# Flamingo block on eight cores: one exponential for a pair of heads, score matmuls interleaved over four row groups, and a fourth weight block split with casting transfers

## The chip, the cores and the metric

The kernel runs on all eight cores of one Trainium2 chip. Each core does one of the eight sequences of the batch, with no traffic between cores. The metric is the device time in microseconds of the slowest core; lower is better.

## The reference, cut to what matters

```python
def _L0_xattn_ref(qkv, y):                      # per sequence: qkv and y are 128 x 256
    q = qkv.reshape(bs * 16, 8, length)         # 16 heads of 8 channels; k = v = y
    weight = einsum('bct,bcs->bts', q * scale, k * scale)
    weight = softmax(weight.astype(float32), axis=-1)
    a = einsum('bts,bcs->bct', weight, v)
x = x + tanh(g_xattn[0]) * xattn(layernorm(x), ctx)
x = x + tanh(g_ffn[0]) * ffn(layernorm(x))
# ffn: a shared expert of 352 and eight routed experts of 176 hidden columns,
#      router: softmax, the best 2 of 4 groups, the best 2 experts,
#      silu(h @ gate.T) * (h @ up.T) @ down.T, summed with the router's weights
```

On each core, attention is between 256 query and 256 key positions for 16 heads of 8 channels, and the feed-forward part is 128 tokens by 256 features through 1760 hidden columns.

## The kernel before, in words

The program is written out by hand for each engine, in order, with semaphores. `SPLIT`, `BLOCKS` (352, 480, 416, 256 and 256 hidden columns) and `RING` (3) are set near line 50.

**Attention** works on pairs of heads, `PAIRS` = 8. Scores are computed with fp32r operands that carry a high and a low part, so K is 32 rows for a head; the four heads of a group sit in four 32-row groups of TensorE. For a pair p:

- `score` (line 600) makes both heads' scores in `S[p % 2]`, two PSUM banks.
- VectorE's `maxima` (from line 426) reduces them to the negated row maxima (L428), and splits these in a high and a low part in `mxs` (L434, L436; semaphore `m_lo`).
- `shift(p)` on TensorE (from line 603) copies the pair's queries through an identity into the bank `shifted` (L608), runs some idle matmuls (`busy`, L574, a 128x256 matmul of zeros into a bank nobody reads) for p < 3, and adds the maxima as two more rows (L613; `m_t`). ScalarE's `shifted_queries` copies the result to `qm` (L352; `m_done`).
- `first_head(p)` and `second_head(p)` compute the scores again, transposed and with the maximum taken off, by `less_maximum` (L619), in `ST[0]` for the even and `ST[1]` for the odd head. `first_head` interleaves the scores of pair p+3 among its own. Each of them waits for the exponential that frees its bank.
- ScalarE's `exponentials(h)` (L356) writes one head's `probs`, 128 x 512 values, one instruction for a head (two halves for the last).
- `values(g, c)` (L666) multiplies four heads' probabilities with the values `vt`, in fp32 and in four column groups; it is issued from p = 2 on, one step in each pair's turn. It needs `vt_set`, which GpSimd gives at L300.
- `attention_copy` moves the product of a group of four heads out of PSUM, group 0 and 3 on ScalarE (L348), 1 and 2 on VectorE (L424); `turn` (L675) transposes it.

The order on TensorE for pair p is `first_head(p)`, `second_head(p)`, `shift(p+1)`, `values`; on ScalarE it is the even head's exponential, `qm` of pair p+1, the odd head's exponential.

After the last pair come the means (L716, L721), the remaining `values` and `turn`, the transposes of x1 (L735) and the **feed-forward part**: `gate_up(j)` (L758) for five blocks. For j < `SPLIT` the weights are in a high and a low part and the product is three fp32r matmuls for each half of the features (`cT_hi` with `wgu_hi`, `cT_hi` with `wgu_lo`, `cT_lo` with `wgu_hi`); the others are plain fp32. Then `act_turn` (L773) and `down` (L783), the output on VectorE (L568) and its DMA.

**GpSimd** makes the parts: for each of the three blocks and for gate and up, `split` casts to `wgu_hi` (L305) and subtracts to `wgu_lo` (L307). Ahead of that on its queue stand the small operations up to `identr` (L297) and `vt` (L300); behind it stands the reciprocal root of the second layer norm (L314), which the router and all tanh operations wait for.

**Transfers** are issued by SP in this order: x, constants, yT (`vtok`), xT, the five weight blocks (L268) and `wd` (L269). ScalarE issues y and the gates.

Of the kernel before, what the change touches and what calls it, by code (L numbers as in the profile page):

```python
# [13 lines left out]
ALU = mybir.AluOpType  # L14
# [65 lines left out]

SPLIT = 3


def flamingo_kernel(nc, x, y, xT, yT, gates_in_dram, wgu_dram, wd_dram, consts, out):
    with ExitStack() as ctx:
# [83 lines left out]
        S = [ps(f"S{n}", [128, 2, TC * L]) for n in range(2)]  # L169
        ST = [ps(f"ST{n}", [128, TC, L]) for n in range(2)]  # L170
        AV = ps("AV", [128, 2, L])
# [55 lines left out]
        tokens_of = (slice(0, 96), slice(96, 128))  # L227
        means = (S[1][:, 1, tokens_of[0]], ST[0][:, 0, tokens_of[1]])
        x1_bank = MR[:, 0, :]
# [45 lines left out]
        def _(pool):  # L275
# [20 lines left out]
            pool.wait_ge(const_in, 16)  # L296
            pool.tensor_scalar(identr[:, :], ident, 1.0, 1.0, ALU.mult, ALU.mult).then_inc(identr_set, 1)  # L297
            pool.wait_ge(v_in, 16)
            pool.wait_ge(gates_done, 1)
            pool.tensor_scalar(vt[:, :, :, 0:CH], vtok[:, :, :].rearrange("p c (h d) -> p c h d", d=CH),  # L300
                               tg[:, 0:1], 1.0, ALU.mult, ALU.mult).then_inc(vt_set, 1)

            def split(j, up):
                c = part_columns(j, up)
                pool.tensor_scalar(wgu_hi[:, c], wgu[:, c], 1.0, 1.0, ALU.mult, ALU.mult).then_inc(w_high[j], 1)  # L305
                pool.wait_ge(w_high[j], up + 1)
                pool.tensor_tensor(wgu_lo[:, c], wgu[:, c], wgu_hi[:, c].bitcast(F32), ALU.subtract).then_inc(w_low[j], 1)  # L307

            for j in range(SPLIT):
                pool.wait_ge(w_in[j], 16)  # L310
                for up in range(2):
                    split(j, up)
            pool.wait_ge(f_ve, 1)
# [3 lines left out]
        def _(act):  # L317
# [35 lines left out]

            def exponentials(h, c=slice(0, TC)):
                act.wait_ge(st_mm, h + 1)
                act.activation(probs[:, h, c, :], ST[h % 2][:, c, :], ACT.Exp).then_inc(exp_done, 1)  # L356

            shifted_queries(0)
            for p in range(PAIRS):
                exponentials(2 * p)  # L360
                if p + 1 < PAIRS:
                    shifted_queries(p + 1)
                    exponentials(2 * p + 1)
                else:
                    for c in range(TC):
                        exponentials(2 * p + 1, slice(c, c + 1))
                if p == 3:
                    attention_copy(0)
            attention_copy(GROUPS - 1)
# [29 lines left out]
        def _(dve):  # L399
# [40 lines left out]
            for p in range(PAIRS):  # L440
                maxima(p)
            attention_copy(1)
            attention_copy(2)
# [127 lines left out]
        def _(pe):  # L571
# [31 lines left out]
            def shift(p):  # L603
                if p:
                    pe.wait_ge(m_done, p)
                else:
                    pe.wait_ge(identr_set, 1)
                pe.matmul(shifted, identr[:, :], qs[:, p // 2, :], start=True, stop=False)  # L608
                if p < 3:
                    busy(4, AV[:, 1, :])  # L610
                pe.wait_ge(m_lo, p + 1)
                for c in range(TC):
                    mm = pe.matmul(shifted[:, 128 * c:128 * c + 128], mxs[:, p % 2, c, :], identr[:, :],  # L613
                                   start=False, stop=(c == TC - 1))
                mm.then_inc(m_t, 1)

            def less_maximum(h, c):
                g, r = h // 4, rows(h % 4)
                return pe.matmul(ST[h % 2][:, c, :], ks[r, g, 128 * c:128 * c + 128], qm[r, g, :], start=True, stop=True)  # L619

            def first_head(p):

                ahead = p + 3
                pe.wait_ge(m_done, p + 1)
                if p:
                    pe.wait_ge(exp_done, 2 * p - 1)
                else:
                    pe.wait_ge(qs_ready[2], 1)
                if ahead < PAIRS:
                    g, i = ahead // 2, 2 * (ahead % 2)  # L630
# [4 lines left out]
                for c in range(TC):  # L635
                    mm = less_maximum(2 * p, c)
                    if c == TC - 1:
# [6 lines left out]

            def second_head(p):
                if p:
                    pe.wait_ge(exp_done, 2 * p)
                else:
                    pe.wait_ge(qs_ready[3], 1)
                for c in range(TC):  # L650
                    mm = less_maximum(2 * p + 1, c)
                mm.then_inc(st_mm, 1)

            def values(g, c):
                last = g == GROUPS - 1
                pe.wait_ge(exp_done, IN_GROUP * (g + 1) + (c if last else 0))
                if c == 0:
# [36 lines left out]
            pe.wait_ge(ks_ready[1], 1)  # L694
            busy(2, AV[:, 1, :])
            pe.wait_ge(ks_ready[2], 1)
# [3 lines left out]
            scores(2)  # L700
            busy(2, AV[:, 1, :])
            for p in range(PAIRS):
                first_head(p)
                if p == PAIRS - 1:
                    turn(1)
                second_head(p)
                if p + 1 < PAIRS:
                    shift(p + 1)
                if p >= 2:
                    values((p - 2) // TC, p % TC)  # L710
                if p == PAIRS - 2:
# [151 lines left out]
```

## Time and profile before

| what | value |
|---|---|
| median of 3 runs | 67.09 us (66.55 to 67.18) |
| the profiled execution | 66.77 us |
| its slowest core (core 1), first to last instruction | 65.0 us |
| spans of the eight cores | 60.5 to 65.0 us |
| mean granted TensorE clock of the cores | 0.737 (core 1) to 0.859 (core 7) |
| busy on core 1 | PE 59.2, PE weight load 44.4, VectorE 29.9, ScalarE 23.6, GpSimd 21.3 us |
| transfers | 6.28 MB, done by about 24 us |

The device time is 1.77 us more than the span of the slowest core. Clock 1.0 is 2.4 GHz and 0.5 is 1.2 GHz; a mean between them is a mixture of stretches at either level. A busy PE is not a PE at its peak, since the ends of matmuls are modelled; so starts are compared, not busy shares. L619 is line 619 of the kernel.

### The profile page before, as it was taken

The page shows a single profiled execution, that of the slowest core. Times are in us where ns is not written, and L with a number is a line of the kernel's source. Part 1 is how long each engine was busy: PE and PEld are TensorE (multiplying, and loading weights), DVE is VectorE, ACT ScalarE, POOL GpSimd, SP SyncE. Part 2 cuts the span into 40 slices and gives each one's busy share as a digit, 9 for nine tenths or more (in the row PEclk, how much of TensorE's full clock was granted, in tenths as well). Part 3 has the DMA queues.
Part 4 walks back from the last instruction along what each step waited for, and adds up shares of the span by engine and source line. Part 5 has one row for each costly group of instructions (what it writes and reads, how often), then busy time and mean ns, then how long its engine had stood idle before and what let it go on. Part 6 is the DMA issues. An engine that isn't in the chain of part 4 may idle for free.

```text
span 65.0 us, 929 instructions; the slowest of 8 cores (60.5 to 65.0 us)
## 1 busy us (share of the span) xinstructions
PE 59.2 (91%) x331; PEld 44.4 (68%) x331; DVE 29.9 (46%) x89; ACT 23.6 (36%) x51; POOL 21.3 (33%) x29
## 2 busy tenths in 40 slices
PE   2999998979799999999999996999999999999930
PEld 2997765857584735746455382988989988888810
DVE  4156299977254639011002050667599894510020
ACT  0945742344356478555334002000541423412300
POOL 6255026999999999900000000001200000000000
PEclk9999999555555555555555555555999999999999
DMA  0526999999999830000000000000000000000002
GB/s 0 168 71 147 357 308 309 314 317 309 289 369 310 353 141 0 0 0 0 0 0 10 0 0 0 0 5 0 0 0 0 0 0 0 5 0 0 0 0 81
DMA packets 1876, 6.28 MB, mean 97 GB/s; under 512 B 336, under 2 KB 1104, under 8 KB 1744
## 3 DMA queue, kind: packets, MB, share of 16 engines
q1 hardware_dynamic: 1584, 6.10, 29.4%
q10 hardware_dynamic: 288, 0.13, 0.7%
q8 instruction: 2, 0.03, 0.2%
q14 instruction: 2, 0.02, 0.1%
HBM read 6.10 MB, written 0.13 MB: 96 GB/s over the span
## 4 chain that ended last, share of the span: by engine, by line
PE 87%; DVE 6%; ACT 2%; issue 1%; DVEq 0%
PE S L758 15%; PE ST L619 12%; PE AV L666 9%; PE MR L783 9%; PE S L574 8%; PE MR L608 6%; PE S L675 4%; DVE S L428 4%; PE ST L758 4%; PE MR L613 3%; PE MR L666 3%; PE AV L574 3%; PE S L716 2%; PE ST L773 2%; PE ST L721 1%; PE S L721 1%
## 5 line engine op out<-in xcount | busy, mean ns | idle before, releaser
L356 ACT ACTIVATE probs<-ST 128x512 f32<-128x512 f32 (+1 forms) x17 | 9.6, 569 | 6.9 <-PE ST L619 6.8
L428 DVE TENSOR_REDUCE S<-S 128x4 f32<-128x1024 f32 x8 | 9.8, 1229 | 4.7 <-PE S L600 4.7
L307 POOL TENSOR_TENSOR wgu_lo<-wgu,wgu_hi 128x960 fp32r<-128x960 f32 (+3 forms) x6 | 11.8, 1959 | 0.5
L619 PEld LDWEIGHTS ST<-qm,ks 32*128 32x128 f32 x32 | 5.7, 293 | 5.8 <-ACT qm L352 4.6
L619 PE MATMUL ST<-qm,ks 32*128 32x256 f32 x32 | 8.4, 482 | 1.3 <-ACT qm L352 0.9
L783 PE MATMUL MR<-wd,hT 128*128 128x256 f32 (+1 forms) x28 | 6.7, 379 | 0.0
L574 PE MATMUL S<-idle 128*128 128x256 f32 x27 | 5.6, 375 | 1.2 <-DVE idle L400 1.2
L666 PE MATMUL AV<-probs,vt 128*32 128x256 f32 x48 | 6.5, 635 | 0.0
L314 POOL TENSOR_TENSOR frs<-fve,mhalf 128x1 f32<-128x1 f32 x1 | 0.6, 553 | 17.7 <-DVE fve L484 17.7
L574 PEld LDWEIGHTS S<-idle 128*128 128x128 f32 x27 | 5.0, 277 | 1.4 <-DVE idle L400 1.2
L305 POOL TENSOR_SCALAR wgu_hi<-wgu 128x960 fp32r<-128x960 f32 (+3 forms) x6 | 5.3, 886 | 0.7 <-DMA wgu<-wgu_dram 0.7
L783 PEld LDWEIGHTS MR<-wd,hT 128*128 128x128 f32 (+1 forms) x28 | 5.0, 190 | 0.6
L600 PE MATMUL S<-ks,qs 32*128 32x256 f32 x32 | 5.3, 421 | 0.0
L352 ACT ACTIVATE qm<-MR 64x256 fp32r<-64x256 f32 x8 | 3.0, 378 | 6.3 <-PE MR L613 6.3
L424 DVE COPY avsb<-AV 128x256 f32<-128x256 f32 x2 | 0.8, 424 | 8.8 <-PE AV L666 8.8
L608 PE MATMUL MR<-qs,identr 128*128 128x256 f32 x8 | 4.5, 557 | 0.0
L613 PEld LDWEIGHTS MR<-identr,mxs 128*128 128x128 f32 x16 | 4.1, 313 | 0.3 <-DVE mxs L436 0.3
L613 PE MATMUL MR<-identr,mxs 128*128 128x128 f32 x16 | 4.1, 354 | 0.1
L758 PE MATMUL S<-wgu,cT 128*128 128x256 f32 x16 | 3.8, 379 | 0.0
L574 PE MATMUL AV<-idle 128*128 128x256 f32 x16 | 3.7, 361 | 0.0
L600 PEld LDWEIGHTS S<-ks,qs 32*128 32x128 f32 x32 | 3.2, 247 | 0.4 <-DVE qs L420 0.2
L608 PEld LDWEIGHTS MR<-qs,identr 128*128 128x128 f32 x8 | 2.2, 275 | 1.7 <-issue 1.6
(132 smaller groups left out, 89.4 us busy)
## 6 DMA issues: line engine op xcount, KB each, us to landing
wd<-wd_dram SPq DMA_DIRECT2D x1, 1792.0 KB, 18.5
wgu<-wgu_dram SPq DMA_DIRECT2D x2, 512.0 KB, 13.7
wgu<-wgu_dram SPq DMA_DIRECT2D x1, 960.0 KB, 10.4
wgu<-wgu_dram SPq DMA_DIRECT2D x1, 832.0 KB, 12.2
wgu<-wgu_dram SPq DMA_DIRECT2D x1, 712.0 KB, 7.6
xn<-x_dram SPq DMA_DIRECT2D x1, 144.5 KB, 3.1
yn<-y_dram ACTq DMA_DIRECT2D x1, 128.0 KB, 3.4
vtok<-yT_dram SPq DMA_DIRECT2D x1, 128.0 KB, 5.6
```

Source lines behind the costliest of these rows:

```text
L305: pool.tensor_scalar(wgu_hi[:, c], wgu[:, c], 1.0, 1.0, ALU.mult, ALU.mult).then_inc(w_high[j], 1)
L307: pool.tensor_tensor(wgu_lo[:, c], wgu[:, c], wgu_hi[:, c].bitcast(F32), ALU.subtract).then_inc(w_low[j], 1)
L356: act.activation(probs[:, h, c, :], ST[h % 2][:, c, :], ACT.Exp).then_inc(exp_done, 1)
L428: dve.tensor_reduce(maxima_of(p), S[p % 2][:, :, :].rearrange("p h (c s) -> p (h c) s", s=L), AX.X, ALU.max, negate=True).then_inc(s_max, 1)
L574: pe.matmul(bank, idle[:, 0:128], idle[:, :], start=True, stop=True)
L600: return pe.matmul(S[p % 2][:, n, L * c:L * c + L], qs[r, g, 128 * c:128 * c + 128], ks[r, g, :], start=True, stop=True)
L608: pe.matmul(shifted, identr[:, :], qs[:, p // 2, :], start=True, stop=False)
L613: mm = pe.matmul(shifted[:, 128 * c:128 * c + 128], mxs[:, p % 2, c, :], identr[:, :], start=False, stop=(c == TC - 1))
L619: return pe.matmul(ST[h % 2][:, c, :], ks[r, g, 128 * c:128 * c + 128], qm[r, g, :], start=True, stop=True)
L666: mm = pe.matmul(av_bank(g)[32 * i:32 * i + 32, :], vt[:, c, h, :], probs[:, h, c, :], start=(c == 0), stop=(c == TC - 1))
L758: mm = pe.matmul((up_bank if up else gate_bank)(j)[:, 0:width], tokens[:, c, :], w[:, c, :], start=(n == c == 0), stop=(n == len(parts) - ...
L783: mm = pe.matmul(y_bank, hT[0:K, c, :], wd[0:K, c, :], start=(c == 0), stop=(c == NC - 1))
```

## The change

It does four things. On the attention's loop: both heads of a pair go through one body, `less_maxima(p)`, whose matmuls alternate between the pair's two row groups and, for the scores of pair p+3, the other two; both banks of the pair, now one tensor `STP`, are filled before one exponential of 128 x 1024 values reads them (the last pair's in two halves by key chunk). The order on TensorE becomes `less_maxima(p)`, `values`, `shift(p+2)`, with `shift(1)` ahead of the loop; on ScalarE it is `qm` of pair p+1, then the exponential of pair p. The copy of group 1 goes from VectorE to ScalarE. The number of idle matmuls goes from 2 and 2 around the first scores to 4 and 4, and in the shifts from 4, 4, 4 to 6, 4, 6, 6. On the weights: four blocks are split in place of three; the high parts are read from HBM a second time by four casting transfers that GpSimd issues after `identr` and ahead of `vt`, and GpSimd computes the low parts alone. One small mean moves to another bank.

```diff
-SPLIT = 3
+SPLIT = 4
@@
-        ST = [ps(f"ST{n}", [128, TC, L]) for n in range(2)]
+        STP = ps("STP", [128, 2, TC, L])
+        ST = [STP[:, n, :, :] for n in range(2)]
@@
-        means = (S[1][:, 1, tokens_of[0]], ST[0][:, 0, tokens_of[1]])
+        means = (S[1][:, 1, tokens_of[0]], AV[:, 1, tokens_of[1]])
@@ gpsimd, after identr and ahead of the waits for vt
+            for j in range(SPLIT):
+                pool.dma_start(wgu_hi[:, block_columns(j)], wgu_dram[:, block_columns(j)]).then_inc(w_high[j], 16)
@@
-            def split(j, up):
+            def low(j, up):
                 c = part_columns(j, up)
-                pool.tensor_scalar(wgu_hi[:, c], wgu[:, c], 1.0, 1.0, ALU.mult, ALU.mult).then_inc(w_high[j], 1)
-                pool.wait_ge(w_high[j], up + 1)
                 pool.tensor_tensor(wgu_lo[:, c], wgu[:, c], wgu_hi[:, c].bitcast(F32), ALU.subtract).then_inc(w_low[j], 1)
             for j in range(SPLIT):
                 pool.wait_ge(w_in[j], 16)
+                pool.wait_ge(w_high[j], 16)
                 for up in range(2):
-                    split(j, up)
+                    low(j, up)
@@ scalar
-            def exponentials(h, c=slice(0, TC)):
-                act.wait_ge(st_mm, h + 1)
-                act.activation(probs[:, h, c, :], ST[h % 2][:, c, :], ACT.Exp).then_inc(exp_done, 1)
+            def exponentials(p, c=slice(0, TC)):
+                act.wait_ge(st_mm, p + 1)
+                act.activation(probs[:, 2 * p:2 * p + 2, c, :], STP[:, :, c, :], ACT.Exp).then_inc(exp_done, 1)
             shifted_queries(0)
-            for p in range(PAIRS):
-                exponentials(2 * p)
-                if p + 1 < PAIRS:
-                    shifted_queries(p + 1)
-                    exponentials(2 * p + 1)
-                else:
-                    for c in range(TC):
-                        exponentials(2 * p + 1, slice(c, c + 1))
-                if p == 3:
-                    attention_copy(0)
+            for p in range(PAIRS - 1):
+                shifted_queries(p + 1)
+                exponentials(p)
+                if p in (3, 5):
+                    attention_copy((p - 3) // 2)
+            for c in range(TC):
+                exponentials(PAIRS - 1, slice(c, c + 1))
             attention_copy(GROUPS - 1)
@@ vector
-            attention_copy(1)
             attention_copy(2)
@@ tensor, shift(p)
-                if p < 3:
-                    busy(4, AV[:, 1, :])
+                if p < 4:
+                    busy((6, 4, 6, 6)[p], AV[:, 1, :])
@@ tensor, less_maxima(p) in place of first_head and second_head
                 pe.wait_ge(m_done, p + 1)
                 if p:
-                    pe.wait_ge(exp_done, 2 * p - 1)
+                    pe.wait_ge(exp_done, p)
                 else:
                     pe.wait_ge(qs_ready[2], 1)
+                    pe.wait_ge(qs_ready[3], 1)
@@
                 for c in range(TC):
-                    mm = less_maximum(2 * p, c)
+                    for n in range(2):
+                        r = rows(2 * (p % 2) + n)
+                        mm = pe.matmul(ST[n][:, c, :], ks[r, p // 2, 128 * c:128 * c + 128], qm[r, p // 2, :],
+                                       start=True, stop=True)
@@ tensor, values(g, c)
-                pe.wait_ge(exp_done, IN_GROUP * (g + 1) + (c if last else 0))
+                pe.wait_ge(exp_done, 2 * (g + 1) + (c if last else 0))
@@ tensor, the order
-            busy(2, AV[:, 1, :])
+            busy(4, AV[:, 1, :])
@@
             scores(2)
-            busy(2, AV[:, 1, :])
+            busy(4, AV[:, 1, :])
+            shift(1)
             for p in range(PAIRS):
-                first_head(p)
+                less_maxima(p)
+                if p >= 2:
+                    values((p - 2) // TC, p % TC)
                 if p == PAIRS - 1:
                     turn(1)
-                second_head(p)
-                if p + 1 < PAIRS:
-                    shift(p + 1)
-                if p >= 2:
-                    values((p - 2) // TC, p % TC)
+                if p + 2 < PAIRS:
+                    shift(p + 2)
                 if p == PAIRS - 2:
                     turn(0)
```

## Rows read from the trace of the kernel before

**Rows 1.** Spans and mean granted TensorE clock of all cores

```profile
core 1: 65.0 us, clock 0.737
...
core 7: 60.5 us, clock 0.859
```

**Rows 2.** Busy by stretch, core 1: start:end and length, engines, then PEclk, DMA share, GB/s

```profile
15.00:20.00 5.00, 4.53 (x27) 3.78 (x28) 2.80 (x4) 2.12 (x5) 4.83 (x5) 0.50 1.08 337
...
45.00:50.00 5.00, 5.00 (x26) 4.62 (x25) 3.87 (x22) 1.56 (x4) 0.55 (x1) 0.92 0.00 0
```

**Rows 3.** Busy by stretch, core 7, same columns

```profile
24.00:28.00 4.00, 4.00 (x21) 2.19 (x21) 0.41 (x1) 2.04 (x5) 3.19 (x3) 0.63 0.00 0
```

**Rows 4.** Chain that ended last, core 7, clock 1.0: start us, us, what

```profile
17.30 0.38 ACT qm L352
...
18.36 0.50 PE ST L619 x2
18.86 0.31 PE MR L608
19.17 0.17 PE MR L613 x2
19.34 0.57 PE AV L666 x8
...
21.31 0.38 ACT qm L352
```

**Rows 5.** Chain that ended last, core 1, pieces at clock 0.5

```profile
12.59 0.85 PE AV L574 x4
...
26.21 0.87 PE ST L619 x4
...
28.93 0.73 PE ST L619 x4
```

**Rows 6.** Groups by line and form, core 1: xcount, busy us, mean ns, idle before

```profile
L428 DVE TENSOR_REDUCE S<-S 128x4 f32<-128x1024 f32 x8 | 9.8, 1229 | 4.7 <-PE S L600 4.7
L356 ACT ACTIVATE probs<-ST 128x512 f32<-128x512 f32 x15 | 8.9, 594 | 6.1 <-PE ST L619 6.0
...
L436 DVE TENSOR_TENSOR mxs<-S,mxs 128x4 fp32r<-128x4 f32 x8 | 1.3, 166 | 0.3
...
L356 ACT ACTIVATE probs<-ST 128x256 f32<-128x256 f32 x2 | 0.7, 382 | 0.7 <-PE ST L619 0.7
```

**Rows 7.** Timeline of PE, core 6: start, us, line, operation

```profile
12.07 0.35 PE L619 MATMUL ST<-qm,ks 32*128 32x256 f32 x1 [0.33 <-DVE mxs L436]
```

**Rows 8.** Chain that ended last, core 7, after the pairs

```profile
27.74 0.62 PE S L675 x2
...
29.08 1.01 PE AV L666 x8
...
37.83 6.71 PE S L758 x24
...
57.90 0.49 DVE yo L568
```

**Rows 9.** Timeline of DVE, core 7

```profile
38.46 0.42 DVE L474 TENSOR_TENSOR cT_lo<-cT,cT_hi 128x256 fp32r<-128x256 f32 x1
```

**Rows 10.** Chain that ended last, core 1, feed-forward blocks at clock 1.0

```profile
48.99 2.29 PE ST L758 x12
...
51.49 1.73 PE S L758 x8
```

**Rows 11.** Page of the profile, core 1: GB/s in 40 slices, and us from issue to landing

```profile
GB/s 0 168 71 147 357 308 309 314 317 309 289 369 310 353 141 0 0 0 0 0 0 10 0 0 0 0 5 0 0 0 0 0 0 0 5 0 0 0 0 81
...
wd<-wd_dram SPq DMA_DIRECT2D x1, 1792.0 KB, 18.5
```

**Rows 12.** Timeline, core 1: GpSimd

```profile
8.99 0.48 POOL L300 TENSOR_SCALAR vt<-vtok,tg 128x256 f32<-128x256 f32 x1 [3.02 <-ACT tg L344]
...
16.34 2.23 POOL L307 TENSOR_TENSOR wgu_lo<-wgu,wgu_hi 128x960 fp32r<-128x960 f32 x1
```

More of the change, by code:

```diff
@@ L615, in shift, with less_maxima @@
                 mm.then_inc(m_t, 1)
[L617 to L621, printed above, removed]
+            def less_maxima(p):
                 ahead = p + 3
@@ L643, in first_head @@
                             mm.then_inc(s_mm, 1)
[L645 to L652, printed above, removed]
             def values(g, c):
                 last = g == GROUPS - 1
-                pe.wait_ge(exp_done, IN_GROUP * (g + 1) + (c if last else 0))
+                pe.wait_ge(exp_done, 2 * (g + 1) + (c if last else 0))
                 if c == 0:
```

## The prediction

> **What bounds the kernel now.** I read the cores first. Core 1 needs 65.0 us at a mean clock of 0.737 and core 7 needs 60.5 us at 0.859 [rows 1]: the same work, and the slowest core is the one with the lowest clock. The stretches say where. On core 1 the clock is already 0.5 from 15 to 20 us and only back at 1.0 soon after 45 us [rows 2]; on core 7 it is 0.63 in the stretch from 24 to 28 us, so it fell there, near 25 us [rows 3]. So a core loses its 2.4 GHz somewhere in the attention part and gets it back only in the feed-forward part. What TensorE did before the fall on core 1 was the start of the pair loop, with gaps while it waited for VectorE's maxima and ScalarE's exponentials; on core 7 it fell after the pairs that have scores to compute were over.
>
> The chain of waits says what the loop costs. At 2.4 GHz it goes through a `qm` of 0.38, an exponential, the second head's matmuls 0.50, the shift 0.31 and 0.17, and the values 0.57; from the `qm` at 17.30 to the one at 21.31 are two pairs, 2.0 us each [rows 4]: ScalarE and TensorE in turns. At 1.2 GHz TensorE alone is the chain: from 26.21 to 28.93 is one pair, 2.72 us [rows 5]. After the loop everything to the output is one TensorE chain, apart from a 0.4 us copy and the output.
>
> **The change, part by part.** The profiled execution took 66.77 us, 1.77 over its span; the median of the runs shown is 67.09. I sum on spans, and add 1.77 and the 0.32 between them at the end.
>
> *The exponential.* Fifteen of the old ones take 0.594 for 512 columns, and the two of 256 take 0.382 [rows 6], so 0.21 for each 256 columns, and one of 1024 costs 0.594 + 2 x 0.212 = 1.02 us. A pair then has 1.02 + 0.38 = 1.40 us on ScalarE instead of 1.57.
>
> *The interleaving.* Four head matmuls in two row groups take two rounds where they took three: the two chunks of the first head, with the second's first chunk beside, then its last. A round is 256 columns, 0.21 us at 1.2 GHz. The pair at low clock falls from 2.72 to about 2.50 [rows 5]. At high clock the whole body should take what the second head's two rounds take, 0.50 [rows 4].
>
> *The new order.* One bank pair serves two pairs in turn, so `less_maxima(p+1)` now waits for the whole exponential of pair p. That is an added wait; behind it on TensorE are the values and the shift, and ScalarE waits for both. The loop becomes: body 0.50, exponential 1.02, and two handovers between engines, 0.07 as between the other pieces of the chain, 1.60 us. Beside the exponential TensorE has values 0.57 and shift 0.48 [rows 4], 1.05 in all, which fits just inside the exponential and its handovers, 1.09; `qm`, 0.38, runs while TensorE does the next body. VectorE needs 1.23 + 0.17 + 0.17 [rows 6], 1.57 with nothing beside. Three engines lie within 0.1 us of each other. I take 1.65 a pair; bounds are 1.57, VectorE's sum, and 2.0, the loop of before. For the first two pairs there are no values but six idle matmuls: 0.85 for four at 1.2 GHz [rows 5], so about 0.64 for six at 2.4, in place of 0.57. They are hidden under the exponential too.
>
> *Ahead of the loop.* `shift(1)` with four idle matmuls now stands ahead of the first body, which waited only for the maxima of pair 1. Idle matmuls end before those maxima; what remains is the two matmuls of L613, 0.17, and a delay of the earlier shift by two idle matmuls, 0.2: 0.35. On core 6, whose inputs landed late, the first body started at 12.07 [rows 7], and becomes 12.42.
>
> *The copies.* Two copies of 0.38 now stand on ScalarE between an exponential and a `qm`. The `qm` was 0.1 ahead of need, so each costs what is left, 0.25 in all for one: 0.5 for both. VectorE loses one copy off the path, worth nothing.
>
> *The clock.* This is the large term. At the early place of the fall TensorE gets 2 + 2 + 2 idle matmuls of full width more ahead of the loop, and 6 + 6 instead of 4 + 4 inside, and the pair turns go from 2.0 and more to 1.65 with the same real work. After the last pair the same work is packed with no longer gaps. So the stretches become denser everywhere that the clock fell. I take it that the clock stays at 1.0 from the first projections to the output. Bounds: that (nothing lost), and core 1's history (low from 12 to 45 us).
>
> Sum to the start of the last body: 12.42 + 7 x 1.65 + 0.5 = 24.5. Then the body, 0.5, and `turn(1)`, 0.62 at low clock [rows 8]. On core 7 all from 29.08 to 37.83 ran at 0.5: 8.75 us [rows 8], of which 0.45 is ScalarE's copy with its handovers. The values there took 1.01 where they take 0.57 at 1.0 [rows 4, 8], a ratio of 0.56. So (8.75 - 0.45 + 0.62) x 0.56 + 0.45 + 0.5 = 5.9. The feed-forward part starts at 30.4.
>
> From 37.83 to 57.90 is 20.07 on core 7 [rows 8]. Its first 24 matmuls took 6.71, mostly at 0.5. At 1.0, twelve of 416 columns take 2.29 [rows 10]; these 24 have 12 x 356 + 12 x 480 = 10,032 columns, so 4.60. But `cT_lo` is ready only at 38.88 [rows 9], 1.05 after the start, when the first four matmuls would be 0.6 in: 0.5 is lost again, 5.1. That is 1.6 less. The fourth block in fp32r is 12 matmuls of 256 columns, 2.29 x 3072 / 4992 = 1.41 against 1.73 [rows 10]: 0.3 less. VectorE's router and act operations then come within 0.3 of TensorE, and I leave 0 for them. 20.07 - 1.9 = 18.2. Start of `yo` to the end of the span is 60.5 - 57.9 = 2.6.
>
> 30.4 + 18.2 + 2.6 = 51.2 us of span, and 51.2 + 1.77 + 0.32 = 53.3 us.
>
> *Transfers and GpSimd.* The high parts add 2.95 + 0.13 = about 3.1 MB (712, 960, 832 and 512 KB) to 6.28. Transfers ran at some 310 GB/s with the engines full [rows 2, 11], so the last lands about 10 us later than its 24: `wd` at about 34. It is first needed by `down(0)`, some 9 us after the start of the feed-forward part, 39: hidden. If SP's and GpSimd's queues share equally from 8 us, the high parts of block 0 land near 12.5, of block 3 near 27. GpSimd's low parts take 1.7 to 2.23 each [rows 12], so blocks 0 to 2 need 11.8 and block 3, 512 columns each, 2.4. Ending near 29.5, it clears the way for the reciprocal root, which VectorE asks for some 2 us into the feed-forward part, 32.5. That cover is 3 us; beyond it each us of delay is one of time. The price of a casting transfer of GpSimd's queue has no row. From below, 310 GB/s like the others; from above the slowest slice with transfers waiting, 71 GB/s [rows 11], where it was small ones. I take the first, as rows of several KB are like the other weight rows, and keep the second for a rival. Issuing them also has no row; the next thing on the queue is `vt`, done at 9.47 after an idle time of 3.02 [rows 12], and needed by the first values, at 12.4 + 2 x 1.65 + 0.5 = 16.2. So four issues may take 9.7, or 2.4 each, before they show.
>
> A rule speaks against this part. The Trainium skill (DMA: Bandwidth & Descriptors, "Issuing engines are not separate DMA queues") says that transfers issued by different engines run on the same 16 engines and interleave. The trace agrees that there is nothing free: the DMA share is 1.08 from 15 to 20 us [rows 2]. By it the time would be as in the sum, which lets the bytes queue up; a separate queue would land `wd` at 24 and change nothing.
>
> The same skill (SBUF — State Buffer, "Who interferes with whom") has GpSimd's descriptor writing locked out while VectorE runs a two-port operation. VectorE's reductions read PSUM here, and no row shows a lock; the rule would touch only the first 0.5 us.
>
> **The rivals.**
>
> *The clock falls late on some core.* After the pairs TensorE waits for an exponential, a copy and the mean, and core 7 lost its clock near 25 us [rows 3]. If a core falls near 25 us, some 5.2 us of chain become 8.7 and the first 1.5 to 3 us of the feed-forward part run at half: 3.5 us more on the slowest core, 56.8 (55 to 59). For it: eight cores, and one suffices. Against: the same work is denser than before.
>
> *The clock still falls at the start of the loop.* Then TensorE alone bounds the loop on that core, as it does on core 1, and what is saved is one round in each of eight pairs, 1.7 [rows 5], 0.3 for block 3, and up to 1 us of waits in the first pairs, of which I take half. Against it stand 0.35 ahead of the loop. Six idle matmuls at 0.21 are 1.28 where four were 0.85 [rows 5], in two pairs: 0.4 after what they replace in waits. So 67.09 - 1.7 - 0.3 - 0.5 + 0.35 + 0.4 = 65.3. For it: core 1 fell so early with four idle matmuls that the margin can't be large. Against: six more at just that place.
>
> *GpSimd blocks `vt` or is late with the low parts.* 1 us of issue more than 2.4 each is 4 us of TensorE standing, with the clock lost in it: 57 to 62.
>
> *The other side: casting transfers are slow, and the reciprocal root comes late.* GpSimd runs in order, so L314 stands behind the low parts of block 3, which stand behind the last casting transfer. The root ends some 2 us into the feed-forward part, so 18.2 - 2 + 2.6 + 2.1 = 20.9 follow it, less some 2 of matmuls that TensorE has then done: 19. It is slower than before once the root comes after 48.5 us, so the last high part lands after 46: 3.1 MB in 38 us, 81 GB/s. At 71 GB/s the last lands at 52, and the time is 73. For it: that rate stands in a slice. Against: it was small rows, and all large ones ran four times as fast.
>
> **How the numbers follow.** Clock high throughout, 53.3 (51.5 to 55): 0.5. Late fall: 0.2. Early fall, 65.3 (63 to 66.3): 0.16. GpSimd late, 57 to 62: 0.07. Slow casting, 68 or more: 0.05; that the parts cancel within 1%: 0.02. All others are faster. The range leaves out most of the early fall and the slow casting, and goes from 51.2 (the loop at VectorE's 1.57 takes off 0.6, an input landing early 0.7, the rest of the router's cover 0.8) to 62.5. About 1% is what a measurement here can tell from no change. Chances: faster 0.92, same 0.03, slower 0.05.
>
> **What would show it.** The cores' clocks: all near 0.95 or more if right, one at 0.75 if the early fall is. The timeline at high clock: L619 starts every 1.65 us; exponentials of 1.02; the first L619 near 12.4; the first L758 near 30.4; the four casting transfers landed by 27; L314 right behind VectorE's L484, not behind L307; `wd` landed before L783. The forecast is wrong if the clock falls in the loop, if pairs take 2 us, or if the feed-forward part waits for GpSimd.

## The result and the profile after

The changed kernel took 57.23 us (median of 4 runs, 56.74 to 58.47) against 67.1 (66.55 to 67.18): a ratio of 0.8528, 95% interval 0.8409 to 0.8647. Ratios and intervals use fast executions only, those in which no die ran longer than the other at a lower clock and the time is near the shortest; of e4 and e9 below there is one such each and of e12 none, so these three are given without a ratio. The profiled execution took 57.53 us with a span of 55.3. First the spans and clocks of the cores (3, 4 and 6, left out, have 54.3 to 54.7 at 0.965 to 0.969):

```profile
core 0: 54.2 us, clock 0.969
core 1: 54.4 us, clock 0.999
core 2: 55.3 us, clock 0.964
...
core 5: 53.4 us, clock 1.000
...
core 7: 54.0 us, clock 0.968
```

Where the cores had 0.737 to 0.859 [rows 1], all now have 0.96 or more, and they lie within 2 us. Next the chain that ended last on core 2 (start us, us, what), against [rows 4, 5 and 8]:

```profile
20.38 1.03 ACT probs L358
21.55 0.52 PE STP L633 x4
22.09 1.02 ACT probs L358
...
24.98 0.50 PE STP L633 x4
...
28.55 1.94 DVE x1T L454
...
32.54 1.29 DVE cT_lo L472
33.88 5.72 PE S L747 x20
39.60 2.29 PE STP L747 x12
42.10 1.41 PE S L747 x12
...
52.65 0.48 DVE yo L566
```

L633 is the new body. One body starts at 21.55 and the last at 24.98, two pairs in 3.43: 1.71 each, where two took 4.0 [rows 4]. The exponential of 1024 columns is 1.02. The body starts 0.14 after the exponential before it has ended (20.38 + 1.03 = 21.41). After the loop VectorE stands in the chain twice for long, with 1.94 us (`x1T`, the sum of attention and input) and 1.29 us (`cT_lo`, the low part of the feed-forward input). The second is the operation that took 0.42 before [rows 9]. Twenty matmuls right behind it take 5.72. The stretches of core 2 (start:end and length, engines, PEclk, DMA share, GB/s) say why, beside [rows 2, 3]:

```profile
20.00:25.00 5.00, 4.36 (x50) 2.29 (x46) 1.86 (x5) 4.43 (x7) 3.17 (x3) 1.00 1.03 319
...
34.00:37.00 3.00, 3.00 (x11) 2.86 (x12) 1.93 (x12) 0.90 (x3) 1.52 (x2) 0.54 0.00 0
37.00:40.00 3.00, 3.00 (x14) 2.61 (x13) 2.86 (x13) 0.66 (x1) 0.00 (x0) 0.89 0.00 0
```

The loop ran at 1.0 throughout. The clock was lost once; by the means of the last two stretches, from about 34.3 to 37.7, just after TensorE had waited for `cT_lo` (1.07 us). Six of the eight cores show one such fall, the other five between 32 and 37.5; cores 1 and 5, the two with about 1.0 above, don't. What GpSimd did meanwhile is in its timeline (start, us, line, operation, idle before and who ended it), to be set beside [rows 12]:

```profile
5.12 2.36 POOL L300 DMA_DIRECT2D wgu_hi<-wgu_dram  x4
9.88 0.47 POOL L303 TENSOR_SCALAR vt<-vtok,tg 128x256 f32<-128x256 f32 x1 [2.40 <-ACT tg L346]
16.82 3.38 POOL L308 TENSOR_TENSOR wgu_lo<-wgu,wgu_hi 128x720 fp32r<-128x720 f32 x2 [6.47 <-DMA wgu_hi<-wgu_dram]
22.03 8.24 POOL L308 TENSOR_TENSOR wgu_lo<-wgu,wgu_hi 128x960 fp32r<-128x960 f32 x4 [1.83 <-DMA wgu_hi<-wgu_dram]
32.27 2.69 POOL L308 TENSOR_TENSOR wgu_lo<-wgu,wgu_hi 128x512 fp32r<-128x512 f32 x2 [2.00 <-DMA wgu_hi<-wgu_dram]
35.10 0.56 POOL L316 TENSOR_TENSOR frs<-fve,mhalf 128x1 f32<-128x1 f32 x1
```

The four issues are cheap, 0.59 each, and `vt` still waits for the gate. But the high parts arrive late: block 0's at 16.8, block 3's at about 32.2. So the low parts run to 34.96 and lie beside the end of attention. Behind them comes the root `frs` (L316), which VectorE's `nm` (L488) waits for. On core 2 that wait is 0.60 us, because its VectorE was late itself; on the other seven cores it is 1.88 to 2.94. GpSimd and VectorE on core 1, which kept its clock and still needed 54.4 us:

```profile
33.45 2.54 POOL L308 TENSOR_TENSOR wgu_lo<-wgu,wgu_hi 128x512 fp32r<-128x512 f32 x2 [2.71 <-DMA wgu_hi<-wgu_dram]
35.95 0.56 POOL L316 TENSOR_TENSOR frs<-fve,mhalf 128x1 f32<-128x1 f32 x1
```

```profile
36.55 0.16 DVE L488 TENSOR_TENSOR nm<-nl,frs 128x1 f32<-128x1 f32 x1 [2.94 <-POOL frs L316]
```

On cores 1 and 4 the chain that ended last goes through exactly this: casting transfer, low part, root, router, and TensorE then waits for VectorE (0.90 and 0.73 us on core 1). So there are two ways in which the late low parts cost time, and core 2 shows only the first. On the page the same is seen as (GB/s by slice, two groups, two transfers; compare [rows 11]):

```profile
GB/s 0 159 139 76 335 351 293 328 284 281 325 345 364 298 334 311 309 325 312 351 322 337 317 172 10 0 0 0 0 0 0 0 0 0 0 12 0 0 0 95
...
L308 POOL TENSOR_TENSOR wgu_lo<-wgu,wgu_hi 128x960 fp32r<-128x960 f32 (+4 forms) x8 | 14.3, 1814 | 10.3 <-DMA wgu_hi<-wgu_dram 10.3
...
L358 ACT ACTIVATE probs<-STP 128x1024 f32<-128x1024 f32 (+1 forms) x9 | 8.3, 929 | 1.5 <-PE STP L633 1.3
...
wd<-wd_dram SPq DMA_DIRECT2D x1, 1792.0 KB, 28.8
...
wgu_hi<-wgu_dram POOLq DMA_DIRECT2D x1, 712.0 KB, 11.6
```

The 16 DMA engines are busy until 33 us, at about the same rate as before; GpSimd idles 10.3 us for the high parts. `wd` lands 28.8 us after its issue instead of 18.5, and nobody waits for it.

### The profile page after: what moved, and what is told of

It reads as the page before. It is cut to its first block, busy times and chain, and to the rows that moved or that the text cites. A ratio compares the mean times of both kernels' runs of the same rounds, so it can differ in the third digit from the quotient of the medians.

```text
span 55.3 us, 963 instructions; the slowest of 8 cores (53.4 to 55.3 us)
## 1 busy us (share of the span) xinstructions
PE 48.0 (87%) x349; PEld 38.1 (69%) x349; DVE 31.9 (58%) x88; ACT 22.7 (41%) x44; POOL 20.9 (38%) x29
## 3 DMA queue, kind: packets, MB, share of 16 engines
q0 software_dynamic: 576, 3.09, 18.3%
## 4 chain that ended last, share of the span: by engine, by line
PE 72%; DVE 10%; ACT 10%; issue 2%; DVEq 0%
PE S L747 16%; PE MR L772 11%; PE S L572 11%; ACT probs L358 7%; PE AV L572 7%; PE STP L633 5%; PE STP L747 4%; DVE x1T L454 4%; PE MR L606 3%; PE S L598 2%; DVE cT_lo L472 2%; PE AV L655 2%; PE STP L762 2%; PE MR L611 2%; PE STP L576 2%
## 5 line engine op out<-in xcount | busy, mean ns | idle before, releaser
L308 POOL TENSOR_TENSOR wgu_lo<-wgu,wgu_hi 128x960 fp32r<-128x960 f32 (+4 forms) x8 | 14.3, 1814 | 10.3 <-DMA wgu_hi<-wgu_dram 10.3
L358 ACT ACTIVATE probs<-STP 128x1024 f32<-128x1024 f32 (+1 forms) x9 | 8.3, 929 | 1.5 <-PE STP L633 1.3
L633 PE MATMUL STP<-qm,ks 32*128 32x256 f32 x32 | 4.0, 324 | 0.9 <-ACT probs L358 0.5
L747 PE MATMUL S<-wgu_hi,cT_lo 128*128 128x480 f32 (+3 forms) x12 | 3.4, 371 | 1.1 <-DVE cT_lo L472 1.1
L572 PEld LDWEIGHTS AV<-idle 128*128 128x128 f32 x30 | 4.0, 188 | 0.3
L747 PE MATMUL S<-wgu_hi,cT_hi 128*128 128x480 f32 (+3 forms) x12 | 3.8, 407 | 0.1
L655 PE MATMUL AV<-probs,vt 128*32 128x256 f32 x48 | 3.8, 391 | 0.0
L633 PEld LDWEIGHTS STP<-qm,ks 32*128 32x128 f32 x32 | 2.5, 183 | 1.7 <-issue 1.5
L747 PE MATMUL S<-wgu_lo,cT_hi 128*128 128x480 f32 (+3 forms) x12 | 3.6, 391 | 0.0
L747 PEld LDWEIGHTS S<-wgu_hi,cT_lo 128*128 128x128 f32 x12 | 2.4, 224 | 1.6 <-DVE cT_lo L472 1.4
## 6 DMA issues: line engine op xcount, KB each, us to landing
wd<-wd_dram SPq DMA_DIRECT2D x1, 1792.0 KB, 28.8
wgu_hi<-wgu_dram POOLq DMA_DIRECT2D x1, 712.0 KB, 11.6
```

What stands on the lines that cost most here:

```text
L358: act.activation(probs[:, 2 * p:2 * p + 2, c, :], STP[:, :, c, :], ACT.Exp).then_inc(exp_done, 1)
L572: pe.matmul(bank, idle[:, 0:128], idle[:, :], start=True, stop=True)
L633: mm = pe.matmul(ST[n][:, c, :], ks[r, p // 2, 128 * c:128 * c + 128], qm[r, p // 2, :], start=True, stop=True)
L655: mm = pe.matmul(av_bank(g)[32 * i:32 * i + 32, :], vt[:, c, h, :], probs[:, h, c, :], start=(c == 0), stop=(c == TC - 1))
L747: mm = pe.matmul((up_bank if up else gate_bank)(j)[:, 0:width], tokens[:, c, :], w[:, c, :], start=(n == c == 0), stop=(n == len(parts) - ...
```

## The experiments

Theory A: the earlier shifts, and with them tighter pairs, bring the gain and hold the clock; the new weight path gives some of it back, by GpSimd's late low parts. Rivals: the idle matmuls alone hold the clock (B); the new weight path takes part in the gain; the late transfers as such, not GpSimd's work, cause the loss. Ratios are to the kernel before, run on the same chip.

**The weight path taken back, and alone.** The changed kernel with the old parts (e1), and the kernel before with the new ones (e2).

```diff
-SPLIT = 4
+SPLIT = 3
@@ gpsimd: no casting transfers, a cast ahead of each subtraction
-                pool.dma_start(wgu_hi[:, block_columns(j)], wgu_dram[:, block_columns(j)]).then_inc(w_high[j], 16)
+                pool.tensor_scalar(wgu_hi[:, c], wgu[:, c], 1.0, 1.0, ALU.mult, ALU.mult).then_inc(w_high[j], 1)
```

> The new pair loop and the new idle matmuls with the old weight path: three blocks, both parts on GpSimd, no casting transfer. Theory (GpSimd's subtractions, late because of the casting transfers, hold up VectorE's two-input operations L454 and L472, and the gap drops the clock once): GpSimd is done by about 28 us, L454 takes 0.36 and L472 0.42, no core falls to 0.5 after 30 us, time 53.5 to 55 in spite of 0.3 more for block 3. Rival (the weight path brings part of the gain, and the 4 us over my forecast are in the loop or the feed-forward part itself): 57 to 58.

> The kernel before with the new weight path alone. Theory: the old loop ends so late that the subtractions are over before VectorE needs its ports, so only the 0.3 us of block 3 is to be had: 66.6 to 67.2, ratio 0.99 to 1.00. Rival (the weight path is worth something by itself): under 65.5.

e1: 54.52 us (54.47 to 61.45), ratio 0.8215 (0.8145 to 0.8285), within the 53.5 to 55 of the theory and 2.7 us better than the changed kernel. Seven cores had spans of 51.6 to 52.5 and no fall of the clock. (Core 7 of its profiled execution needed 59.6, because until 24 us its matmuls had the durations of 1.2 GHz though its row shows 1.000; the other three executions don't have this.) e2: 67.01 (66.15 to 71.28), ratio 0.9994 (0.9824 to 1.0164), the same within 1.1 us either way. So the gain is in the attention part, and the new weight path costs 2.7 us where the clock is high and is not seen where it is low: there, on six cores, `x1T` starts only after 37 us, when GpSimd's low parts are done (by 36.4), and takes 0.36. VectorE's timeline of e1, core 1:

```profile
28.07 0.70 DVE L453 TENSOR_TENSOR x1T<-aT,xTsb 128x192 f32<-128x192 f32 x1
...
31.35 0.43 DVE L471 TENSOR_TENSOR cT_lo<-cT,cT_hi 128x256 fp32r<-128x256 f32 x1
```

Here GpSimd is done at 28.56. `x1T` took 0.70 beside its last instruction (0.36 on five other cores), and `cT_lo` only 0.43.

**The idle matmuls taken back, and alone.** Changed kernel with the old counts (e3), kernel before with the new ones (e4).

```diff
-            busy(4, AV[:, 1, :])
+            busy(2, AV[:, 1, :])
... (at both places)
-                if p < 4:
-                    busy((6, 4, 6, 6)[p], AV[:, 1, :])
+                if p < 3:
+                    busy(4, AV[:, 1, :])
```

> The changed kernel with the old counts of idle matmuls (2, 2 and 4, 4, 4). Theory A, as in the prediction (idle matmuls carry the clock over the start of the loop): at least one core falls before 20 us and the time is 61 to 65. Theory B (the denser loop does it alone): no early fall, 56.5 to 57.5.

> The kernel before with the new counts of idle matmuls alone, old loop and old weights. Theory A (they only save the start): no core falls before 15 us, but with 2.0 us pairs all fall between 19 and 28 us, as cores 0 and 7 did: 62 to 64. Theory B (they are the whole gain): all clocks over 0.95, 56 to 59.

e3: 57.67 (57.34 to 58.05), ratio 0.8675 (0.8573 to 0.8777), with no early fall on any core; theory A is out, theory B missed by 0.2, and the intervals of e3 and the changed kernel overlap, so the added idle matmuls of that kernel show no worth. Its slowest core, 4 (55.4 us), kept 1.000 throughout: there the root came at 37.09, and the chain runs through it. e4: 68.22 (68.04 to 68.36) beside 67.07. Its cores split:

```profile
core 0: 62.1 us, clock 0.863
core 1: 55.4 us, clock 1.000
...
core 3: 55.8 us, clock 1.000
...
core 6: 55.7 us, clock 1.000
core 7: 66.2 us, clock 0.768
```

Both expectations missed (62 to 64, 56 to 59). More idle matmuls alone keep the clock on three cores here and fail on five: cores 2 and 4 fell near 14 us, core 7 at 17, cores 0 and 5 only near 26.5, after the pairs that have scores to compute. They gain nothing in the time of the slowest. The three give something else: the old order at full clock needs 55.4 to 55.8 us where e1, with the same idle matmuls and weights, needs some 52.2. The new attention is worth 3.4 at the same clock. On core 1 of before the rest is, by estimate, the clock: 65.0 - 55.6 = 9.4 (the 55.6 has 14 more idle matmuls in it).

**The order alone.** First e1 without one exponential (e7), and e1 without interleaving (e8); then both and with the old idle counts (e9).

```diff
@@ e7, in e9 too
-                act.activation(probs[:, 2 * p:2 * p + 2, c, :], STP[:, :, c, :], ACT.Exp).then_inc(exp_done, 1)
+                    act.activation(probs[:, 2 * p, c, :], STP[:, 0, c, :], ACT.Exp)
+                    act.activation(probs[:, 2 * p + 1, c, :], STP[:, 1, c, :], ACT.Exp).then_inc(exp_done, 1)
@@ e8, in e9 too
-                    for n in range(2):
-                        ...
+                    less(0, c)
...
+                less(1, 0)
+                less(1, 1).then_inc(st_mm, 1)
```

> The kernel of e1_old_weights with two exponentials of 512 columns for each pair but the last, both behind the same wait. Theory (ScalarE's exponential is in the loop's chain): 2 x 0.594 - 1.02 = 0.17 more a pair, pairs 1.88 apart in place of 1.71, 1.2 us more than e1: 55.5 to 56. Rival (VectorE's 1.57 or TensorE bounds the loop): pairs stay at 1.71 to 1.75, within 0.4 us of e1.

> The kernel of e1_old_weights with the body's matmuls in the old order: the even head's two chunks among the scores, then the odd head's two. Theory (a third round, on the chain): 0.11 to 0.2 more a pair, 0.8 to 1.5 us more than e1. Rival (PE has room beside the exponential): within 0.3 us of e1.

> The kernel of e1_old_weights with everything of the loop's change undone but its order: two exponentials a pair, the odd head's matmuls last, the old counts of idle matmuls. What stays: both banks filled behind one wait, shift(p+2) behind the values, qm of pair p+1 ahead of pair p's exponentials. Theory (the order takes qm and the shift out of the loop's chain, and the shorter pairs keep the clock): pairs 1.75 to 1.85 apart, no fall before 30 us, 54.5 to 56. Rival (each of the three parts is dispensable alone, but together they carry the clock): a core falls in the loop, 60 to 65.

e7: 54.67 (54.60 to 54.74), 0.8149 (0.8093 to 0.8205); its pairs start every 1.76 us instead of 1.72, where 1.88 was expected. e8: 54.55 (54.52 to 54.63), 0.8129 (0.8084 to 0.8174), 1.73. So the single exponential is worth 0.04 a pair and interleaving nothing that can be seen; in the time neither shows, and both theories missed (55.5 to 56, and 0.8 to 1.5 over e1) while both rivals held. e9: 59.68 (59.52 to 62.95) beside 66.86, where the theory had 54.5 to 56. Six of its cores keep 1.0 and have spans of 51.6 to 52.6; core 6 (54.2 us, 0.937) and core 2 (57.9 us, 0.846) lost the clock near 16 us. The stretches of core 2:

```profile
10.00:15.00 5.00, 4.64 (x41) 3.61 (x41) 4.78 (x11) 2.55 (x6) 4.49 (x4) 1.00 0.98 310
15.00:20.00 5.00, 4.50 (x38) 2.28 (x38) 3.88 (x7) 3.55 (x9) 4.83 (x5) 0.61 1.03 326
```

It is not chance of one execution: in each of the five at least two cores ended below 1.0 by 0.06 or more. Where e3, e7 and e8 each take back one part and keep the clock through the loop, the three taken back together lose it. I read the three as margin; which of them weighs most was not run. Then the order in the kernel before, with nothing else (e10): both heads keep their own bank and their own wait.

```diff
@@ scalar
+                if p + 1 < PAIRS:
+                    shifted_queries(p + 1)
                 exponentials(2 * p)
                 if p + 1 < PAIRS:
-                    shifted_queries(p + 1)
                     exponentials(2 * p + 1)
@@ tensor
+            shift(1)
             for p in range(PAIRS):
...
-                if p + 1 < PAIRS:
-                    shift(p + 1)
                 if p >= 2:
                     values((p - 2) // TC, p % TC)
+                if p + 2 < PAIRS:
+                    shift(p + 2)
```

> The kernel before with one edit: the shift two pairs ahead, behind the values, and qm ahead of both exponentials. The heads keep their own bodies, waits and exponentials; old weights, old idle matmuls. Theory (the cycle of second head, shift, qm, exponential is what made a pair 2.0): pairs at 1.7 to 1.85, clock kept, 54.5 to 56.5. Rival (what matters is that one wait replaced two): pairs stay near 2.0, the clock falls in the loop, over 60.

e10: 54.81 (54.61 to 55.07), 0.8207 (0.8171 to 0.8243). This one edit brings 2.4 us more than the whole change, and as much as the whole new attention in e1. The chain of its core 1:

```profile
16.32 0.57 PE AV L667 x8
16.89 0.32 PE MR L609
17.38 0.31 PE ST L620
17.83 0.57 PE AV L667 x8
18.40 0.31 PE MR L609
...
19.48 0.57 PE AV L667 x8
```

TensorE alone is the chain in this stretch, with values and shift and body one behind the other: 1.51 and 1.65 between the values, 1.57 on the mean from the first body (12.66) to the last (23.62). (On core 3 the first pairs hang on VectorE's maxima instead, which follow each other every 1.54 us.) That is less than the 1.71 of the changed kernel. With one exponential or two (e7), interleaved or not (e8), that one stays at 1.72 to 1.76. The nearest neighbour is e9, which has e10's order, idle matmuls and two exponentials: on its core 1, at full clock, a pair takes 1.79 (first body 12.49, last 24.99). Beyond small moves (one copy on ScalarE, one mean's bank, the place of `turn(1)`) it differs in that both heads wait for both exponentials, where in e10 a head's matmuls wait only for that head's. So I put the 0.2 down to this wait; it was not changed alone. No core fell early. One fell late, core 6 (53.1 us, 0.968), and it is the core where GpSimd's last subtraction, 26.58 to 28.53, held `x1T` for 1.68 us. Why e9 fell early, in all five executions, and e10 in none of its four (no core under 0.968) isn't settled; e10 with more idle matmuls wasn't tried.

**Where the 2.7 us of the weight path are.** Four edits: SP holds the later blocks and `wd` back until the last casting transfer has landed (e5); the low parts of blocks 2 and 3 are left out, a memset of zeros in their place (e6; so two blocks lack their correction); four blocks with both parts made on GpSimd and no casting transfer (e11); three blocks with casting transfers (e12).

```diff
@@ e5, SP, after the first four blocks
+            sp.wait_ge(w_high[SPLIT - 1], 16)
@@ e6, j >= 2
-                pool.tensor_tensor(wgu_lo[:, c], wgu[:, c], wgu_hi[:, c].bitcast(F32), ALU.subtract).then_inc(w_low[j], 1)
+                    pool.memset(wgu_lo[:, c].bitcast(F32), 0.0).then_inc(w_low[j], 1)
@@ e11
-                pool.dma_start(wgu_hi[:, block_columns(j)], wgu_dram[:, block_columns(j)]).then_inc(w_high[j], 16)
+                pool.tensor_scalar(wgu_hi[:, c], wgu[:, c], 1.0, 1.0, ALU.mult, ALU.mult).then_inc(w_high[j], 1)
@@ e12
-SPLIT = 4
+SPLIT = 3
```

> The changed kernel, but SP issues the fifth weight block and wd only once the last casting transfer has landed, so that the four split blocks get all of the bandwidth. Theory (casting transfers are late because they share the engines with what nobody needs yet): the last high part lands at 23 to 25 us in place of 32, GpSimd is done by about 28, L454 and L472 run at their old 0.36 and 0.42, no core falls to 0.5 after 30 us; wd lands by 33, in time: 53.5 to 55. Rival (casting transfers have their own slow rate): they land at about 30 still, wd lands after 38, and the time is 57 or more.

> The changed kernel with the low parts of blocks 2 and 3 left out: GpSimd writes zeros there (memset, no read) at the same places of its queue. The transfers, waits and TensorE's work stay. Theory (VectorE's two-input operations wait for a GpSimd operation that reads SBUF): L454 takes 0.36 and L472 0.42, no fall after 30 us, 53.5 to 55. Rival (the transfers, or the new place of the mean, make them long): L454 stays near 1.9 and the time at 57.

> The changed kernel without casting transfers: four blocks split, both parts on GpSimd. GpSimd is then busy until 28.6 + 2 x 1.8 = 32.2. Theory (a late GpSimd costs, whoever made it late): L454 and L457-like operations of VectorE held up again, and the reciprocal root late by little, 55 to 57.5. Rival (the casting transfers themselves disturb): 54 to 54.5, as e1 less 0.3.

> The changed kernel with three blocks split in place of four, high parts by casting transfers. The last high part that matters lands at about 27, the low parts end near 30.5. Theory: L454 is held up, L472 isn't, 55.3 to 56.5, between e1 and the changed kernel. Rival (only the fourth block is at fault): 54 to 54.7.

e5: 56.95 (56.36 to 57.79), 0.8409 (0.8333 to 0.8485); the expectation missed. On core 7 block 3 landed near 27.6 in place of 32.2, but GpSimd was then busy without a pause from 22.76 to 33.83: its own work had become the bound, and the two `x1T` took 1.40 and 1.47.

e6: 55.4 (54.72 to 56.05), 0.8178 (0.8098 to 0.8257), 0.4 over the range expected. The timelines of GpSimd and VectorE on its core 4:

```profile
27.69 1.52 POOL L311 MEMSET wgu_lo<- 128x832 f32 x2
```

```profile
28.36 0.36 DVE L457 TENSOR_TENSOR x1T<-aT,xTsb 128x192 f32<-128x192 f32 x1
...
31.61 0.42 DVE L475 TENSOR_TENSOR cT_lo<-cT,cT_hi 128x256 fp32r<-128x256 f32 x1
...
35.66 0.16 DVE L491 TENSOR_TENSOR nm<-nl,frs 128x1 f32<-128x1 f32 x1 [2.35 <-POOL frs L319]
```

GpSimd is busy beside `x1T` here as well, but with a memset; `x1T` takes 0.36, and `cT_lo`, with nothing beside it, 0.42 or 0.43, on every core. The mean clocks are 0.997 to 1.000, and no core shows the late fall. (The zeros are not what keeps it: TensorE comes to them only after 35 us, past the time of the falls.) So the long `x1T` and `cT_lo` come from GpSimd's subtraction beside them, and the fall goes with TensorE's wait for these; e1, with real low parts that are done early, shows the same. What is left is the late transfer: the last high part lands at 34.1 and 34.9 on cores 4 and 5 and at 32.7 to 33.4 on the others, the root is queued behind it, and `nm` waits 2.35 us here, 3.96 on core 5 and 1.3 to 2.4 elsewhere. Core 5 needs 54.2, core 4 53.4, the others up to 52.8.

e11: 55.88 (55.50 to 56.16), 0.8357 (0.8271 to 0.8443), as expected, GpSimd done at 31.96; one core fell once (53.8 us), the others have 51.8 to 52.8. e12: 57.81 (56.51 to 61.41), where 55.3 to 56.5 was expected: on core 1 block 0 landed at 18.2, the low parts ran until 32.05, and `x1T` took 1.63 and 1.47 (`cT_lo` was free on seven cores, as expected). So the hold-up doesn't need the fourth block: with three blocks, the casting transfers' late landing is enough to move GpSimd's reads beside VectorE's last operations. What the fourth block costs beside them e12 can't say, as its executions scatter over 4.9 us. e11 differs from the changed kernel in the casting transfers alone; it is 1.35 us faster, but the intervals of the two ratios overlap a little, so that the casting transfers alone cost this much is likely and not shown.

## Why the prediction was right or wrong

The forecast was 53.3 with 51.2 to 62.5, the measurement 57.23. Direction, most of the gain and nearly the pace of the loop came as forecast; the clock after the loop and the transfers did not, and the time is 3.9 us over its number. On spans it is 55.3 - 51.2 = 4.1: 0.5 up to the last body, 1.0 from there to the feed-forward part, 2.6 in its first 24 matmuls. That 57.23 lies near the 56.8 of the rival with a late fall is luck: the clock cost 1.5 here, not that rival's 3.5.

*The loop: right in sum, with two errors that cancel.* The first body started at 12.98 on core 2 instead of 12.42. "Idle matmuls end before those maxima" failed: the maxima of pair 1 were ready at 12.16, and the idle matmuls held L611 until 12.71. (Core 6, from which the 12.42 was worked out, started at 12.36, but its first maxima also began 0.4 us earlier than before.) From the first body to the last it took 12.00, forecast 7 x 1.65 + 0.5 = 12.05. But the spacing was 1.71 for 1.65, 0.4 more in all; I had the handovers too small: 0.14 from exponential to body, where I took 0.07 for both together. And the 0.5 for ScalarE's two copies was about nothing: with a copy between them two exponentials start 1.73 and 1.72 apart, without one 1.71. The exponential was 1.02 as worked out. The step on interleaving (2.72 to 2.50 at low clock) was never in play. The order was entered as "an added wait" and no gain was put to it by itself; e10 shows that it is what brings the gain, and e9 beside e10 suggests that the merged wait is what costs.

*The clock: held in the loop, not to the output.* I gave the idle matmuls and the tighter pairs as one reason. The runs part them: idle matmuls alone hold it on three cores of eight (e4), and the changed kernel holds it without the added ones (e3); the order of e10 holds it through the loop on all (0.994 or more on seven of them, and one late fall). "I take it that the clock stays at 1.0 from the first projections to the output" failed at 34 us: of the 5.1 taken for the first 24 matmuls, 7.7 was measured (31.91 to 39.60). The 20 behind the wait took 5.72 where e10's core 1, at 1.0, took 4.18: 1.5 of clock. 0.9 is the longer `cT_lo`, and 0.2 was too little in the sum. What followed was as summed: 13.05 from 39.60 to `yo`, 18.2 - 5.1 = 13.1 in the forecast; and 2.65 after `yo`, forecast 2.6.

*From the last body to the feed-forward part: 6.93 in place of 5.9.* VectorE's `x1T` took 1.94, where it takes 0.36 without GpSimd's reads (e6). e1's core 3, with `x1T` at 0.36, needs 6.22 for the same way (24.64 to 30.86), so 0.3 was mis-sized and 0.7 is the hold-up; the rest of the 1.6 was hidden.

*The step that failed: transfers and GpSimd.* "If SP's and GpSimd's queues share equally from 8 us, the high parts of block 0 land near 12.5, of block 3 near 27." They landed at 16.8 and 32.2. The queues' packets, megabytes and share of 16 engines, from 8 to 12 us and from 17 to 23 us, core 2:

```profile
q1 hardware_dynamic: 141, 0.96, 75.9%
q0 software_dynamic: 45, 0.26, 23.5%
...
q0 software_dynamic: 189, 1.24, 66.5%
q1 hardware_dynamic: 184, 0.66, 35.2%
```

Not equal: q0, GpSimd's, had a quarter at first. And I asked only whether the late low parts delay the root, with a cover (time to spare) of 3 us, not whom they stand beside. The cover failed too. On core 2 it cost nothing by itself only because VectorE was late as well (low parts done at 34.96, root at 35.10, its input ready at 35.02). On cores 1 and 4 the root came near 36 and stands in the chain; core 1, at a clock of 0.999, needed 54.4 us where e1's cores at 1.0 need 51.6 to 52.5. The rule I weighed, that queues of different issuers interleave on the same engines (the Trainium skill, DMA: Bandwidth & Descriptors, "Issuing engines are not separate DMA queues"), agrees with the trace: `wd` needed 28.8 us instead of 18.5.

*The rivals.* The late fall came on six cores, though some 7 to 9 us later than I placed it and for another wait than those I named. It goes with the hold-up of VectorE: on the two cores that kept the clock the two `x1T` took 1.32 and 1.88 us together (0.58 when free) and `cT_lo` 0.42; on the six others either `x1T` took 2.45 and more or `cT_lo` over 1 us. That is no rule: in e12 core 5 kept the clock with 2.71, in e11 core 1 with a `cT_lo` of 1.10. That the clock still falls early in the loop stands in e9 (two cores, near 16) and e4 (three, at 14 to 17), not in the change. `vt` was never blocked: 0.59 an issue, against the 2.4 that could be borne. Slow casting was real but not that slow: 3.09 MB in 27 us from the issue is 114 GB/s, above the 81 of the turning point. The 0.3 of the fourth block stands in the chain as forecast (1.41 against 1.73 [rows 10]), but for it the change paid more than it saved: 2.7 on balance (e1).

## What to carry to other kernels

When two engines take turns in a loop, first move the producer of the next turn's input one turn ahead: here this edit of a few lines alone gave 66.9 to 54.8 us, part of it by the order at the same clock (the new attention as a whole: 3.4) and the larger part by the clock that it keeps (by estimate up to 9.4 on a core). When work moves to an engine off the path, ask not only whether it is done in time but whose operations it lies beside; GpSimd's subtractions, done at 34.96 instead of 28.56, made two of VectorE's on the path 1.6 and 0.9 us longer, and on other cores the root behind them late. And a merge that saves a fixed cost (one exponential for two, 0.04 us a pair) seems to cost more by the wait for the whole: 1.71 a pair against 1.57 with a wait for each head.

## What the runs showed of the hardware

A VectorE operation with both inputs in SBUF is held until GpSimd's subtraction beside it ends. In the timeline of VectorE in the changed kernel, core 2:

```profile
28.55 1.94 DVE L454 TENSOR_TENSOR x1T<-aT,xTsb 128x192 f32<-128x192 f32 x1
...
30.90 0.22 DVE L454 TENSOR_TENSOR x1T<-aT,xTsb 128x64 f32<-128x64 f32 x1
...
32.54 1.28 DVE L472 TENSOR_TENSOR cT_lo<-cT,cT_hi 128x256 fp32r<-128x256 f32 x1
```

The first ends at 30.49, 0.2 after GpSimd's group of four (22.03 + 8.24 = 30.27); the second `x1T`, in GpSimd's pause, took 0.22; `cT_lo` ends at 33.82, 0.3 after the first of GpSimd's next two instructions (32.27 + 1.27 = 33.54). On cores 3 and 6 the first `x1T` likewise ends 0.2 after the subtraction beside it (29.84 and 29.63; 29.77 and 29.56). The operations just ahead, `rec` and `aT` (0.31, 0.36), have one input in PSUM and weren't held beside the same subtraction, nor was `x1T` beside a memset (e6). The Trainium skill has this (SBUF — State Buffer, "Who interferes with whom"): a VectorE instruction with two inputs in SBUF contends with a GpSimd instruction that reads SBUF, not with one that only writes it. The runs agree on both halves, and give the size: up to 1.6 us for an operation of 0.36. The prediction weighed another rule of this section, on descriptors, and didn't ask this one of `x1T` and `cT_lo`, though both have two inputs in SBUF.

The first casting transfer, issued at 5.12, moved nothing before about 8 us (from 5 to 8 the hardware queue took 94.9% of the 16 engines' time and GpSimd's queue has no row), and its 712 KB took 11.6 us to land.

TensorE's granted clock differs much between cores of the same program (before: 0.737 to 0.859; e4: 0.768 to 1.000); the runs show it, and not its cause. And a granted clock of 1.000 in the rows is not proof of the rate: core 7 of e1's profiled execution shows it in every stretch, while until 24 us its idle matmuls start 0.21 us apart, as at 0.5 [rows 5].
